# Residuals and first spectral sums as accumulating transfers on GpSimd's queue

### What is the reference?

```python
# block 1: gated long convolution
up = einsum('bld,de->ble', norm(x), in_w) + in_b          # 256 -> 768 channels
uc = short_conv(up, 3 taps); x0, x1, v = split(uc)
vx = v * x1
y  = irfft(rfft(vx, n=2L) * rfft(k, n=2L))[..., :L] + vx * filt_bias
x  = x + norm(einsum('bld,de->ble', y * x0, out_w) + out_b)
# block 2: channel mix
xr, xk = mu_r * h + (1 - mu_r) * h_prev, mu_k * h + (1 - mu_k) * h_prev   # h = norm(x)
x  = x + norm(sigmoid(xr @ W_r.T) * (square(relu(xk @ W_k.T)) @ W_v.T))
# blocks 3 and 4: linear attention with a three-level MLP; experts merged per batch
```

### What does the change do?

GpSimd's first sum of products, `tensor_tensor` on `pm`, becomes a transfer of one half of `pm` onto the other with `accum_op=ADD`, issued on GpSimd's queue; the second sum stays on GpSimd. The layout of `pm` is changed so that both halves are contiguous in a partition. Both residual additions become accumulating transfers from DRAM straight onto `z`, and the loads of the residuals, their buffers and semaphores go. A tiny `tick` operation stands ahead of each transfer of products.

```diff
@@ channel_mix
-    x_res, z, r = ([ph.sb(f"{n}{b}", [P, TT, D]) for b in range(2)] for n in ("x_res", "z", "r"))
+    z, r = ([ph.sb(f"{n}{b}", [P, TT, D]) for b in range(2)] for n in ("z", "r"))
+    late.at += 2 * TT * D * 4
...
-        def load_res(p, par):
-            wait(sp, added, 2 * p + par - 1)
-            sp.dma_start(x_res[par][:, :, :], tokens(x_dram, 2 * p + par)).then_inc(res_loaded[par], 16)
         def store(p, par):
-            sp.wait_ge(added, 2 * p + par + 1)
+            sp.wait_ge(added[par], 16 * (p + 1))
...
         def add(p, par):
             pool.wait_ge(back.done, 2 * p + par + 1)
-            pool.wait_ge(res_loaded[par], 16 * (p + 1))
-            pool.tensor_tensor(z[par][:, :, :], z[par][:, :, :], x_res[par][:, :, :], ALU.add).then_inc(added, 1)
+            pool.dma_start(z[par][:, :, :], tokens(x_dram, 2 * p + par), accum_op=ALU.add).then_inc(added[par], 16)
@@ hyena
                 for n in range(2):
+                    m = pm[2 * (k % 2) + n]
                     c = 8 * i + 2 * k + n
+                    wait(pool, ticked, c)
+                    pool.wait_ge(mul, c + 1)
+                    pool.tensor_tensor(tick[:, :], consts["one"][:, 0:1], consts["one"][:, 0:1], ALU.mult).then_inc(ticked, 1)
+                    pool.dma_start(m[:, 0, :, :, :], m[:, 1, :, :, :], accum_op=ALU.add).then_inc(comb[n], 16)
+                for n in range(2):
                     m = pm[2 * (k % 2) + n]
-                    pool.wait_ge(mul, c + 1)
-                    pool.tensor_tensor(m[:, :, :, 0, :], m[:, :, :, 0, :], m[:, :, :, 1, :],
-                                       ALU.add).then_inc(comb, 1)
-                    pool.wait_ge(comb, c + 1)
+                    pool.wait_ge(comb[n], 16 * (4 * i + k + 1))
                     if n == 0:
                         wait(pool, i_mm, 4 * i + k - 1)
-                    pool.tensor_tensor(yf[k % 2][:, :, n, :], m[:, :, 0, 0, :], m[:, :, 1, 0, :],
+                    pool.tensor_tensor(yf[k % 2][:, :, n, :], m[:, 0, :, 0, :], m[:, 0, :, 1, :],
                                        ALU.add if n else ALU.subtract).then_inc(half, 1)
...
         def add(p, par):
-            pool.wait_ge(back.done, 2 * p + par + 1)
-            pool.wait_ge(res_loaded[par], 16 * (p + 1))
-            pool.tensor_tensor(z, z, residual[par], ALU.add).then_inc(added, 1)
+            i = 2 * p + par
+            pool.wait_ge(back.done, i + 1)
+            src = x_dram[bass.ds(i * SEQ, SEQ), :].rearrange("(t p) d -> p t d", p=P)
+            pool.dma_start(z, src, accum_op=ALU.add).then_inc(added, 16)
...
-                if kind == "x0":
-                    wait(dve, added, i - 1)
...
-                        last = dve.tensor_tensor(pm[2 * (k % 2) + n][:, :, part, :, :], src, k_all, ALU.mult)
+                        to = pm[2 * (k % 2) + n][:, :, :, part, :].rearrange("p s o d -> p o s d")
+                        last = dve.tensor_tensor(to, src, k_all, ALU.mult)
```

More of the change, by code:

```diff
@@ L410, in channel_mix @@
     x_loaded = [ph.sem(f"x_loaded{b}") for b in range(2)]
-    res_loaded = [ph.sem(f"res_loaded{b}") for b in range(2)]
     stored = [ph.sem(f"stored{b}") for b in range(2)]
@@ L424, in channel_mix @@
     z_done = ph.sem("z")
-    added = ph.sem("added")
+    added = [ph.sem(f"added{b}") for b in range(2)]
     w_loaded = ph.sem("w_loaded")
@@ L442, in load @@
             sp.dma_start(x[par][:, :, :], tokens(x_dram, 2 * p + par)).then_inc(x_loaded[par], 16)
-        def load_res(p, par):
-            wait(sp, added, 2 * p + par - 1)
-            sp.dma_start(x_res[par][:, :, :], tokens(x_dram, 2 * p + par)).then_inc(res_loaded[par], 16)
         def store(p, par):
-            sp.wait_ge(added, 2 * p + par + 1)
+            sp.wait_ge(added[par], 16 * (p + 1))
             sp.dma_start(tokens(y_dram, 2 * p + par), z[par][:, :, :]).then_inc(stored[par], 16)
         def body(do):
-            do(-1, load_res)
             do(4, load)
@@ L2299, in hyena @@
     z = zy[:, :].rearrange("p (t d) -> p t d", d=D)
-    residual = [t[:, :, :].rearrange("p a (b d) -> p (a b) d", d=D) for t in x0]
     front = TokenNorm(ph, "front", 2 * TT)
+    tick = ph.sb("tick", [P, 1])
     pE = [ph.ps(f"pE{n}", [P, BLK]) for n in range(2)]
@@ L2316, in hyena @@
     mul = ph.sem("mul")
-    comb = ph.sem("comb")
+    comb = [ph.sem(f"comb{n}") for n in range(2)]
+    ticked = ph.sem("ticked")
     half = ph.sem("half")
@@ L2341, in sync @@
     def sync(sp):
[L2342 to L2347, removed]
         def load(p, par):
@@ L2358, in store @@
             i = 2 * p + par
-            sp.wait_ge(added, i + 1)
+            sp.wait_ge(added, 16 * (i + 1))
             dst = y_dram[bass.ds(i * SEQ, SEQ), :].rearrange("(t p) d -> p t d", p=P)
@@ L2363, in body @@
         def body(do):
-            do(-1, load_residual)
             do(2, load)
@@ L2371, in sync @@
         steps.rest(2)
-        load_residual(*LAST)
         yield
```

### What does the profiler show before the change?

The page is one execution under the profiler, slowest core; times in us unless marked ns, Lnnn a source line. Parts: engine busy times, 40 slices in busy tenths (PEclk is TensorE's granted clock), DMA queues, the critical chain, the costliest instruction groups (busy, mean ns, idle before and its releaser), DMA issues.

```text
span 3047.6 us, 43144 instructions
## 1 busy us (share of the span) xinstructions
PE 2803.6 (92%) x16148; PEld 2138.3 (70%) x16148; DVE 1797.8 (59%) x3407; ACT 1423.1 (47%) x2328; POOL 804.6 (26%) x615
## 2 busy tenths in 40 slices
PE   2588888896898999998999999999999999999998
PEld 1245555554676787877888887777877787778897
DVE  3579889884675666664543535353535352556655
ACT  1233333321564334443655645555555555554554
POOL 0045555554785122111010202010101010111112
PEclk9799999998998999999999999999999999999999
DMA  1101111101343111003010104241324033568641
GB/s 48 38 21 49 42 48 42 35 28 55 115 163 114 34 42 41 31 31 112 1 42 15 49 8 159 97 166 56 125 97 166 32 125 99 192 207 254 219 131 56
DMA packets 167085, 257.81 MB, mean 85 GB/s; under 512 B 12084, under 2 KB 135942, under 8 KB 157713
## 3 DMA queue, kind: packets, MB, share of 16 engines
q1 hardware_dynamic: 166928, 255.73, 25.4%
HBM read 188.59 MB, written 67.11 MB: 84 GB/s over the span
## 4 chain that ended last, share of the span: by engine, by line
PE 77%; DVE 9%; ACT 4%; issue 4%; POOL 1%; DMA 1%; DVEq 0%; POOLq 0%; SPq 0%; ACTq 0%
PE t_pg L95 8%; PE t_pg L96 8%; PE t_pg L97 8%; PE t_pH L95 4%; PE t_pH L1297 4%; PE t_pH L97 4%; PE t_pH L1299 4%; PE t_pH L1298 4%; PE t_pH L96 4%; PE hy_pF L2674 3%; DVE hy_pm L2542 2%; PE la_pA L95 2%; PE t_pT L2005 2%; PE la_pS L1108 2%; PE la_pA L96 2%
## 5 line engine op out<-in xcount | busy, mean ns | idle before, releaser
L1274 DVE TENSOR_TENSOR t_gp_lo<-t_gp_lo_whole,t_gp_hi 128x512 fp32r<-128x512 f32 x512 | 415.0, 813 | 716.7 <-ACT t_gp_hi L1269 713.9
L1264 ACT ACTIVATE t_gp_lo_whole<-t_pg,t_b 128x512 f32<-128x512 f32 x384 | 262.4, 683 | 411.1 <-PE t_pg L97 406.0
L95 PE MATMUL t_pg<-t_hp_hi,t_w_lo 128*128 128x512 f32 x1024 | 408.2, 399 | 0.0
L96 PE MATMUL t_pg<-t_hp_lo,t_w_hi 128*128 128x512 f32 x1024 | 405.1, 396 | 0.0
L97 PE MATMUL t_pg<-t_hp_hi,t_w_hi 128*128 128x512 f32 x1024 | 404.7, 395 | 0.0
L1269 ACT ACTIVATE t_gp_hi<-t_gp_lo_whole 128x512 fp32r<-128x512 f32 x512 | 323.7, 632 | 16.3
L1297 PE MATMUL t_pH<-t_w_hi,t_gp_lo 128*128 128x256 f32 x1024 | 290.5, 284 | 0.0
L1299 PE MATMUL t_pH<-t_w_hi,t_gp_hi 128*128 128x256 f32 x1024 | 287.2, 280 | 0.0
L1298 PE MATMUL t_pH<-t_w_lo,t_gp_hi 128*128 128x256 f32 x1024 | 287.1, 280 | 0.0
L95 PEld LDWEIGHTS t_pg<-t_hp_hi,t_w_lo 128*128 128x128 f32 x1024 | 194.0, 189 | 48.1 <-ACT t_gp_lo_whole L1264 9.2
L97 PEld LDWEIGHTS t_pg<-t_hp_hi,t_w_hi 128*128 128x128 f32 x1024 | 194.2, 190 | 44.7
(11 more groups left out here) (269 smaller groups left out, 5505.3 us busy)
## 6 DMA issues: line engine op xcount, KB each, us to landing
t_tw<-expert_rows_dram SPq DMA_DIRECT2D x64, 1024.0 KB, 7.2
t_xres<-x_after SPq DMA_DIRECT2D x32, 512.0 KB, 5.3
t_base<-base_rows_dram SPq DMA_DIRECT2D x64, 256.0 KB, 7.6
batch_weights<-t_mw SPq DMA_DIRECT2D x64, 256.0 KB, 2.2
t_raw<-batch_weights SPq DMA_DIRECT2D x128, 128.0 KB, 5.8
hy_x<-u_dram SPq DMA_DIRECT2D x16, 512.0 KB, 4.0
hy_x<-u_dram SPq DMA_DIRECT2D x8, 1024.0 KB, 5.8
x_after<-hy_zy SPq DMA_DIRECT2D x8, 1024.0 KB, 4.3
```

The source lines that it names most:

```text
L95: pe.matmul(out, w_lo, x_hi, start=start, stop=False)
L96: pe.matmul(out, w_hi, x_lo, start=False, stop=False)
L1264: act.activation(self.g[s], self.pg[s][:, :], ACT.Gelu_apprx_tanh, bias=bias).then_inc(self.g_done, 1)
L1274: dve.tensor_tensor(self.gp[s][1][:, :], self.g[s], self.gp[s][0][:, :].bitcast(F32), ALU.subtract).then_inc(self.lo_done, 1)
```

### How fast was the old version?

| | |
|---|---|
| time, median of 3 runs | 3045.66 us |
| time of the profiled execution | 3049.43 us |
| its span in the trace | 3047.6 us |
| mean granted TensorE clock | 0.963 |
| TensorE busy | 2803.6 us, 92% |
| VectorE busy | 1797.8 us, 59% |
| ScalarE busy | 1423.1 us, 47% |
| GpSimd busy | 804.6 us, 26% |
| DMA, packets | 167085 packets, 257.81 MB, mean 85 GB/s |
| stretch 160 to 740 us (convolution) | TensorE 503.95, VectorE 490.00, GpSimd 332.14 of 580 us; DMA busy share 0.12 |
| stretch 740 to 980 us (channel mix) | TensorE 208.35, VectorE 159.36, GpSimd 172.12 of 240 us; DMA busy share 0.40 |

### What did the forecast say?

In the convolution TensorE, the busiest engine, was taken to idle once per sequence behind VectorE's taps, stretched by GpSimd. The sum was -34 + 14 and about +7, or -13 us: 3033 us, range 2998 to 3100.

### Did it help?

Run time went down by 0.94%.

The changed kernel takes 3017.72 us (median of 4 runs, 3015.43 to 3019.33) against 3045.65 us before: 27.9 us less, a ratio of 0.9906 with a 95% interval of 0.9889 to 0.9923. It is faster, by about twice the 13 us that were forecast. The two profiled executions have spans of 3013.8 and 3047.6 us.

A forecast was written before the change was run, and what follows sets the result against it.

The forecast's parts named there:

- the first term of the sum: Convolution: most of TensorE's 33.7 us of waiting for evictions behind VectorE's taps, in 7 waits, would go; entered as -34 us.
- The forecast for the convolution: Eight sequences: -34 us of TensorE's waiting, +14 us for sums of products that come later as transfers.
- the taps were stretched by GpSimd's work, and would shrink: Convolution: taps into hy_acc take 3165 ns against 1285 ns into hy_x; 16 stretched taps hold 30 us that should go.
- 34 us of TensorE's waiting would go: Convolution: TensorE idles once per sequence for the projections' evictions, 33.7 us in 7 waits; most of it to be won.
- the sums of a block would come 0.6 us later: Convolution: 8.9 us a frequency block against 8.3; about three blocks back to back, 1.8 us later, 14 us over eight sequences.
- the two estimates: A frequency block's sums: 7.1 us at plain transfer speed, 10.7 us if accumulation doubles the data time; middle 8.9 us.
- 7 us more for the last sequence and the two hand-overs between stages: About +7 us for the exposed last sequence and two hand-overs where a residual transfer takes the place of an addition.
- The way to the other side: Convolution: slow accumulating transfers, 14 us a block, cost 11 us in each of eight sequences; about 3130 us; slower, 0.39.

### Why was the prediction wrong?

The main cause of the outcome: GpSimd's additions held up VectorE's operations of the short convolution, TensorE waited for these once per sequence, and behind such a wait its granted clock was 0.50. With GpSimd's first sums alone made by transfers the kernel took 3016.4 us, as little as with the whole change (3017.7 us), from 3044.7 us.

The step that failed is the first term of the sum: it priced TensorE's gap ahead of the transposes of the folded sequence at its idle time, 34 us, and put the slow clock behind the gap at nothing. The forecast for the convolution was 34 us less and 14 us more, 20 us less. Measured from its first to its last product it became 31.0 us shorter: 14.4 us less idle time of TensorE, and 16.6 us less busy time for the same 1545 matmuls, for which the sum had no term. Stretch by stretch, from the starts of the same instructions in each trace (us):

| stretch | before | whole change | first sums alone | convolution's residual alone | mix's residual alone |
|---|---|---|---|---|---|
| convolution, first to last product | 548.1 | 517.1 | 517.9 | 528.0 | 548.1 |
| from there to the mix's last transpose | 211.1 | 208.1 | 213.8 | 207.4 | 211.2 |
| from there to the last part's first load | 450.3 | 457.3 | 450.4 | 450.2 | 458.0 |

- That the taps were stretched by GpSimd's work, and would shrink, was right. With the convolution's residual alone moved to a transfer, the six taps beside it fell from 5.41 to 1.28 us while all other taps kept their durations, and the kernel took 3023.0 us. The size was read from a mean: of the 16 taps that were to save 30 us, four were short already (1285 ns), six took about 2170 ns and six 5411. In the changed kernel seven still took about 2175 ns beside GpSimd's second sums, and the saving was 23.9 us. The Trainium skill, page "SBUF — State Buffer", section "Who interferes with whom", says that a VectorE instruction with two SBUF inputs contends with a GpSimd instruction that reads SBUF and not with one that only writes. By that rule, this case agrees: with extra GpSimd fills in the changed kernel, VectorE's products and taps that overlapped only a fill took 1224 to 1286 ns, as long as alone; the same product of two SBUF tiles took 2.80 us where it overlapped an extra addition; and VectorE's products with one input in PSUM took 1207 to 1226 ns in the kernel before, 84 of them beside an addition.
- The forecast that 34 us of TensorE's waiting would go nearly held for the waiting alone: ahead of the transposes of the folded sequence it fell from 38.0 to 8.5 us, 29.5 us. After 5.92 us of idling the granted clock was 0.50 in the transposes, and 1.00 once the gap was gone. The transposes fell from 29.5 to 18.7 us of busy time and the forward transforms behind them from 130.1 to 121.6 us, while the inverse transforms rose from 125.2 to 128.1.
- The forecast that the sums of a block would come 0.6 us later, 14 us in all, was near. It took 1.3 us for a second sum, where the kernel before had a mean of 1555 ns and the changed kernel 1436. One transfer of 512 KB landed in 4.8 us, between the two estimates; three blocks took GpSimd 28.7 us (391.5 to 420.2) against 27.4 (407.7 to 435.1). TensorE's idle time ahead of the inverse transforms rose from 3.1 to 13.1 us, 8.5 of these 10.0 us before the last product. Another 5.1 us, which the sum left out, came up ahead of the transposes of the input (9.0 to 14.1 us, waiting for ScalarE's evictions).
- The forecast of 7 us more for the last sequence and the two hand-overs between stages came out at 4.0 us, from two terms of opposite sign: 3.0 us less from the convolution's last product to the mix's last transpose, 7.0 us more behind that. The first holds a loss of 1.5 us in the last sequence's sums (from its last product's start to the end of the last sum 6.4 us before, 7.9 after). The second is the mix's residual, which alone made the kernel 10.6 us slower, 7.7 of them in that stretch of its trace.
- Beside the first sums, the convolution's residual is worth 6.5 us by the table: 0.8 in the convolution and 5.7 behind it. Its last addition, 3.18 us on the chain of waits at 744 us with only the first sums moved, stood ahead of the mix's work on GpSimd. This is read from traces; the first sums and that residual without the mix's were not tried together.
- The way to the other side, transfers far below plain speed, did not come: 4.8 us for 512 KB within SBUF. From DRAM the accumulating ones took 7.4 us for 512 KB, where plain loads of that size took 3.9 and 5.8 in the same kernel, and 9.7 us for 1 MB, where the plain load before took 5.8.

The gains don't add: 28.3 us and 21.7 us alone, for the first sums and for the convolution's residual. Both close the same gap of TensorE (38.0 us to 8.5 and to 19.1), and once it is closed GpSimd's sums set the pace: with extra additions on GpSimd in the changed kernel it took 3044.5 us with the gap still at 8.5 us, and with the first sums left out altogether 3003.0 us.

### What carries over to other kernels?

Where a VectorE operation shows several durations for one shape, look at what GpSimd does at that moment: here the long ones were the price of a GpSimd addition. Look at single instructions too, since the mean of 3165 ns stood for 1285, 2170 and 5411 ns. Price a recurring gap of TensorE at its idle time and at the slow clock behind it, and compare busy times of the same instructions before trusting a sum of waits. An accumulating transfer is good where its latency can hide, and bad where a chain waits for it, as at the end of the mix: the mix's residual is better left an addition, by 10.6 us with it alone. By the traces the best pair would be the first sums and the convolution's residual; no run tried it.

### What did the runs show of the hardware?

- An accumulating transfer of 512 KB from SBUF to SBUF costs GpSimd 0.95 us to issue and lands 4.8 us after the issue (4.4 to 7.1); from DRAM, 512 KB cost 1.33 us to issue and 1 MB 1.60 us.
- The Trainium skill, page "DMA: Bandwidth & Descriptors", section "Anatomy of one DMA — SWDGE (gpsimd) path", fits a transfer from GpSimd's queue at 2.0 us plus bytes over 436e3; for 512 KB that is an estimate of 3.2 us. The accumulating ones here took 4.8 us within SBUF, so the fit was 1.6 us short for them.
- A VectorE tap of 128x1024 took 1.28 us alone and 5.41 us when it started 1.2 us into a GpSimd addition of 128x2048; it ended 1.1 us behind the addition.
- A GpSimd fill of 128x1024 took 1.40 us on average and an addition of the same size 2.39 us in the same place.
